# Attention stage of a decoder layer: the mask's addend made later, a second filler in eight steps, and the context's value projection in two column halves

## What was changed

The wait for the mask and the making of `mb`, `idb` and `rank` move from ahead of the loop on VectorE into its step 9. The first eight steps issue two fillers each instead of one. The value projection of the context was 8 products of 256 columns, one at every second step of steps 32 to 47, with one filler in each of the other steps; it becomes 16 products of 128 columns, one a step, and these steps have no filler.

```diff
@@ context_product
     if step < TOTAL_AT:
         at = step - CTX_AT
         return (0, at) if at >= 0 else None
-    at = step - (TOTAL_AT + 2)
-    if 0 <= at < KC:
-        return 1, at
-    at -= KC
-    return (2, at // 2) if 0 <= at < 2 * KC and at % 2 == 0 else None
+    group, k = divmod(step - (TOTAL_AT + 2), KC)
+    return (1 + group, k) if 0 <= group < CTX_GROUPS - 1 else None
@@ constants
+MASK_AT = 9
-CTX_AT, CTX_END = TOTAL_AT - KC, TOTAL_AT + 2 + 3 * KC
+CTX_AT, CTX_GROUPS = TOTAL_AT - KC, 4
+CTX_END = TOTAL_AT + 2 + (CTX_GROUPS - 1) * KC
@@ project_context, tensor engine
                 else:
-                    mm = pe.matmul(psC[:, 2 * C:2 * C + KV], cf[:, k].rearrange("p a c -> p (a c)"), wv[:, k, :],
+                    half = slice((i - 2) * KV // 2, (i - 1) * KV // 2)
+                    mm = pe.matmul(psC[:, 2 * C + half.start:2 * C + half.stop], cf[:, k].rearrange("p a c -> p (a c)"), wv[:, k, half],
                                    start=(k == 0), stop=(k == KC - 1))
-                if (i, k) == (2, KC - 1):
+                if (i, k) == (CTX_GROUPS - 1, KC - 1):
                     mm.then_inc(ctx_full, 1)
@@ the loop, tensor engine
                 if h < 2:
-                    fill(1, spare)
+                    fill(2, spare)
@@ ahead of the loop, vector engine
             for w in range(FIRST):
                 maxima(w)
-            dve.wait_ge(mask_in, 16)
-            dve.tensor_scalar(mb[:], mk[:], -MASKED, MASKED, ALU.mult, ALU.add)
-            dve.tensor_copy(idb[:], idf[:]).then_inc(fixed, 1)
-            for e in range(E):
-                dve.memset(rank[:, e:e + 1], float(E - e))
@@ the loop, vector engine
+                if step == MASK_AT:
+                    dve.wait_ge(mask_in, 16)
+                    dve.tensor_scalar(mb[:], mk[:], -MASKED, MASKED, ALU.mult, ALU.add)
+                    dve.tensor_copy(idb[:], idf[:]).then_inc(fixed, 1)
+                    for e in range(E):
+                        dve.memset(rank[:, e:e + 1], float(E - e))
```

## The computation

```python
x = x + attn(layernorm(x), ln_w, ln_b, Wq, Wk, Wv, Wo)     # self-attention, 8-bit activations, ternary weights
x = x + xattn(layernorm(x), ctx, ctx, w_q, w_k, w_v, w_out, mask)
x = x + ffn(layernorm(x), route_w, A, Bw)                   # one expert of 8, rank 16

def xattn(q, k, v, w_q, w_k, w_v, w_out, mask):             # ctx is (4, 64, 1024)
    query, key, value = q @ w_q.T, k @ w_k.T, v @ w_v.T     # key, value: 256 columns, 8 groups of 32
    scores = einsum('bghnd,bgsd->bghns', query, key) / 32 ** 0.5
    scores = where(mask, scores, finfo.min)                 # mask is (512, 64)
    out = einsum('bghns,bgsd->bghnd', softmax(scores), value)
    return out @ w_out.T
```

## Where the time went without the edit

| | before |
|---|---|
| time, median of 3 | 248.88 us (248.46 to 249.2) |
| the profiled execution | 249.22 us |
| its span, slowest core | 246.7 us (cores 1 and 6) |
| spans of cores 0 to 7 | 242.5, 246.7, 244.6, 242.6, 241.4, 244.7, 246.7, 245.5 us |
| mean granted TensorE clock of cores 0 to 7 | 0.992, 0.965, 0.979, 0.986, 1.000, 0.986, 0.971, 0.986 |
| busy on core 1: PE, DVE, ACT, POOL | 86%, 78%, 61%, 56% |

### Profiler output for the unedited kernel

How to read it: one execution, slowest core, us unless ns; L and a number is a source line. 1 busy time by engine, 2 the same in 40 slices (tenths; PEclk the granted TensorE clock), 3 DMA queues, 4 the chain that set the end, 5 groups by cost and what they waited for, 6 DMA issues and landing times.

```text
span 246.7 us, 5545 instructions; the slowest of 8 cores (241.4 to 246.7 us)
## 1 busy us (share of the span) xinstructions
PE 213.0 (86%) x2184; PEld 138.8 (56%) x2184; DVE 192.5 (78%) x387; ACT 150.2 (61%) x243; POOL 138.6 (56%) x186
## 2 busy tenths in 40 slices
PE   5504999999759879999999988699989999999983
PEld 2103757343433446767676657448989885665551
DVE  0799968999677668999988899687977545585864
ACT  2153988663666989979887978754456554233120
POOL 0073735555899899455667687233889839003130
PEclk9999999999995877999999999999999999999999
DMA  6899999500789520334243059691000000000004
GB/s 151 302 317 331 316 319 319 193 0 0 191 208 305 154 88 5 89 97 164 85 127 113 25 137 320 234 288 49 1 3 3 3 0 0 3 0 4 0 0 171
DMA packets 11613, 31.56 MB, mean 128 GB/s; under 512 B 4162, under 2 KB 4546, under 8 KB 10948
## 3 DMA queue, kind: packets, MB, share of 16 engines
q1 hardware_dynamic: 11008, 31.07, 40.6%
q10 hardware_dynamic: 580, 0.14, 0.3%
HBM read 30.14 MB, written 1.05 MB: 126 GB/s over the span
## 4 chain that ended last, share of the span: by engine, by line
PE 44%; DVE 15%; ACT 7%; issue 3%; DMA 3%; SPq 1%; DVEq 0%; ACTq 0%
PE a_psO L1194 10%; PE a_psM L1194 5%; DVE a_lo L1693 4%; PE a_psM L1102 4%; PE a_psS L1130 3%; DMA a_mk<-mask 3%; PE a_psM L1220 3%; ACT a_pt L1440 2%; PE a_psC L1194 2%; ACT a_junk L1451 2%; DVE a_nm L1689 2%; PE a_psO L108 1%; PE a_psS L1265 1%; DVE a_pt L1741 1%; PE a_psO L1147 1%
## 5 line engine op out<-in xcount | busy, mean ns | idle before, releaser
L1623 POOL TENSOR_TENSOR a_lo<-a_pt 128x512 f16<-128x512 f32 x40 | 44.0, 1120 | 18.4 <-ACT a_pt L1440 17.9
L1689 DVE TENSOR_REDUCE a_nm<-a_psM 128x1 f16<-128x512 f32 x60 | 39.9, 688 | 9.3 <-PE a_psM L1102 8.8
L1440 ACT ACTIVATE a_pt<-a_psS 128x512 f32<-128x512 f32 x64 | 36.9, 591 | 10.9 <-PE a_psS L1130 10.4
L1102 PE MATMUL a_psM<-a_st 96*128 96x512 f16 x60 | 24.4, 418 | 3.9 <-DVE a_nm L1689 3.3
L1130 PE MATMUL a_psS<-a_st 97*128 97x512 f16 x64 | 25.8, 403 | 2.2 <-ACT a_pt L1440 1.4
L1147 PE MATMUL a_psO<-heads,a_lo 128*128 128x33 f16 x256 | 25.4, 178 | 1.7 <-issue 1.7
L1145 PE MATMUL a_psO<-heads,a_pt 128*128 128x33 f16 x256 | 25.7, 179 | 0.3 <-DVE xt L1701 0.3
L1145 PEld LDWEIGHTS a_psO<-heads,a_pt 128*128 128x128 bf16 x256 | 22.1, 98 | 7.0 <-issue 2.4
L1146 PE MATMUL a_psO<-heads,a_pt 128*128 128x32 f16 x256 | 25.4, 178 | 0.0
L1146 PEld LDWEIGHTS a_psO<-heads,a_pt 128*128 128x128 bf16 x256 | 21.0, 98 | 4.3 <-issue 0.5
L1147 PEld LDWEIGHTS a_psO<-heads,a_lo 128*128 128x128 f16 x256 | 20.7, 96 | 0.0
(11 more groups left out here) (303 smaller groups left out, 658.9 us busy)
## 6 DMA issues: line engine op xcount, KB each, us to landing
p_raw_q<-wqT SPq DMA_DIRECT2D x8, 512.0 KB, 23.2
a_raw<-woT SPq DMA_DIRECT2D x8, 512.0 KB, 3.6
xt<-x SPq DMA_DIRECT2D x4, 512.0 KB, 8.9
Wo<-wo_nat SPq DMA_DIRECT2D x4, 512.0 KB, 21.7
a_raw<-wq SPq DMA_DIRECT2D x4, 512.0 KB, 5.5
a_pt<-wout SPq DMA_DIRECT2D x4, 512.0 KB, 8.0
a_raw<-wout SPq DMA_DIRECT2D x3, 512.0 KB, 11.4
p_nat_k<-wk_nat SPq DMA_DIRECT2D x1, 1024.0 KB, 12.8
```

What stands on the lines that cost most here:

```text
L1102: pe.matmul(bank[:], st[0:96, g % ST_RING, 1 + pr, t * P:(t + 1) * P], st[0:96, g % ST_RING, 0, :], start=True, stop=True).then_inc(m_full, 1)
L1440: act.activation(pt[:, h % 3, c, :], psS[step % 2][:], ACT.Exp).then_inc(s_free, 1)
L1623: ins = pool.tensor_tensor(lo[:, h % 3, c, :], pt[:, h % 3, c, :], pt_hi[h % 3][:, c, :], ALU.subtract)
L1689: dve.tensor_reduce(nm[:, g % 2, t, pr:pr + 1], bank_of(w)[0][:], AX.X, ALU.max, negate=True).then_inc(m_free, 1)
```

## Timing with the edit

New time over old: 0.9845, so faster.

The change took 245.57 us (median of 5 runs) beside 248.97 us for the kernel before: a ratio of 0.9845, 95% interval 0.9815 to 0.9876, about 1.6% faster. One of the five executions (257.36 us) is in the median but not in the ratio, since the cores of one die ran at a lower granted clock in it (0.89 to 0.92). Measured once more beside other kernels it was 0.9834, 0.9805 to 0.9863.

What follows compares the result with a forecast made beforehand. GpSimd, busy 7.80 of 8 us at the loop's head, was taken to limit the gain. The terms 1.7 + 1.5 - 0.8 + 0.2 = 2.6 us gave 246.3 us, 8 times in 10 between 244.0 and 248.7 us.

Steps and rivals of the forecast that it cites:

- The mask's wait is on the chain and worth 1.7 us: Head of the attention loop, core 1: taking VectorE's 1.27 us idle and 0.45 us addend off the chain saves about 1.7 us.
- The slow cores win another 1.5 us through the clock: Loop head: slow cores, granted 0.77 against core 4's 1.00, win 1.5 us of its 5.3 us lead beyond the wait.
- The second fillers cost 0.8 us: First eight steps: eight extra fillers at 0.16 us, 1.3 us if all on the chain, counted as 0.8 us lost.
- The column halves bring 0.2 us: Steps 32 to 47: 128-column products take 0.26 to 0.35 us, saving 1.4 us to none; 0.2 us counted.
- The way to the other side, GpSimd and ScalarE hold the head anyway: Loop head: removing the wait brings nothing, fillers cost their full 1.3 us, time 250.2 us; chance of slower 0.11.

## Review

### Why the time fell, and what of the prediction held

The prediction said 246.3 us, and 245.57 us was measured. The number was met, but for the greater part by a cause that the forecast did not have; that the terms it did have added up to nearly the same was luck.

**The main cause is when a block of TensorE's instructions arrives.** In the kernel before, TensorE stands still before its 1,320th matmul record, at about 150 us and near the end of the attention loop, for 0.8 to 1.9 us, because a 16 KB transfer of instructions starts late behind bulk weight loads. Sixteen matmuls of one column, whose results nobody reads, put where the change adds instructions, with nothing else changed, took 0.9871 (0.9837 to 0.9905) of the time; the whole change took 0.9834 (0.9805 to 0.9863) when it was measured again. Holding back three 512 KB loads, with TensorE's instructions unchanged, took 0.9885 (0.9846 to 0.9923). In these three the mean standstill fell from 1.5 us to 0.1 to 0.3 us, and the tail, from the last matmul for the maxima to the first filler behind the loop, from 19.0 to between 17.6 and 17.8 us. The tail less the standstill is 17.5 us on every core of every profiled execution (17.46 to 17.57 us, 88 cores), so nothing else changed in it. Parts of the change that left the standstill at a mean of 1.9 us brought little: mask and column halves took 0.9960 (0.9925 to 0.9995), mask and fillers 0.9937 (0.9912 to 0.9962).

In the first profiled execution of the change the standstill was gone on only four cores, with spans of 239.8 to 241.2 us. The other four still stood for 1.1 to 1.9 us, and their spans were 242.6 to 243.9 us, among them core 1, the slowest (1.3 us).

The time falls by more than the mean standstill, and not all of that is accounted for. The slowest core sets the time, and each core has its own wait: if every core of the kernel before lost its own, its slowest span would fall from 246.7 to 244.9 us, an estimate from its profiled execution, while the sixteen matmuls gained 3.2 us. The clock is a second part: from the standstill on core 1 was granted 0.85 from 150 to 154 us and 0.50 from 154 to 156 us, and took 6.1 us from the first filler behind the loop to the first output product; cores without a standstill took 4.4 us. But core 6, as slow in that execution, kept its clock there and took 4.0 us.

Point by point:

- *The mask's wait is on the chain and worth 1.7 us.* The wait was there (1.27 us idle, on the chain of waits), and it went. But the mask's addend moved alone took 0.9983 (0.9950 to 1.0017) of the time, about 0.4 us. The failed step is that a wait on the chain is worth its length. In that run five cores stood still again, at about 82 us, for 0.9 to 2.8 us before the matmul of step 8, until a small copy of row maxima had landed; it took 4.9 to 6.8 us from issue to landing, on DMA engines filled to 0.95 on core 1. The forecast did not have this copy. It named GpSimd as a bound and did not put it into the sum: where the copy was in time, GpSimd and ScalarE were busy for 7.84 to 8.00 of 8 us, but no run tested whether they hold the head.
- *The slow cores win another 1.5 us through the clock.* This failed. With the mask's addend moved alone core 1 was granted 1.00 instead of 0.77 from 70 to 78 us, but from 78 to 86 us only 0.64 instead of 0.81: its clock fell to 0.50 at 80.2 us, after TensorE had waited 1.0 us for ScalarE. With one-column matmuls for the second fillers the clock was 0.67 in that stretch, and the kernel still took 0.9849 (0.9799 to 0.9900). That core 4 ended 5.3 us ahead of the slowest was read as the worth of its head; but only 2.2 us of the distance to core 1 lay between the first maximum and step 32. Of the rest, 0.4 us lay ahead of it, 0.6 us in the tail, where core 1 stood still longer (1.9 against 1.3 us), and 2.1 us just behind the tail, where core 1's clock had fallen.
- *The second fillers cost 0.8 us.* As work they cost nothing that can be measured: alone they took 0.9985 (0.9949 to 1.0021). As eight more instructions they were needed: without them the change took 0.9960 (0.9925 to 0.9995), and with matmuls of one column in their place 0.9849.
- *The column halves bring 0.2 us.* The mechanism and the size of the product held: 0.31 us for 128 columns, estimated at 0.26 to 0.35 us. The stretch from the first value product to the last matmul for the maxima took 0.4 us less in every kernel that has the halves, so the 0.2 us was too small. Their eight more matmul records counted for more than that: mask and fillers without the halves took 0.9937 (0.9912 to 0.9962), the whole change 0.9834.
- *The way to the other side, GpSimd and ScalarE hold the head anyway.* Its outcome came nearly true, since moving the mask's addend brought almost nothing, though on five cores through the late copy; the fillers' cost did not come.

Shown are the place of the standstill in the instruction stream, that it ends 0.86 to 1.57 us behind an instruction transfer, and that it shrinks or goes either with sixteen more matmuls or with less bulk traffic. Not settled is why eight more records did not help (mean standstill 1.8 to 1.9 us) and sixteen did. The traces narrow it: the transfer takes 0.9 to 1.9 us, and no longer where TensorE stands still than where it does not, but it starts at TensorE's 1,268th to 1,319th matmul record in the kernels with none or eight more, at the 1,232nd to 1,281st in those with sixteen more (the first execution of the change apart, 1,224th to 1,309th), and at the 1,215th to 1,267th with the loads held back. No run tested other numbers, and the trace does not show when the transfer is asked for.

### What to carry to other kernels

When an edit changes the number of instructions of an engine, part of its effect may be when its instruction blocks arrive: look for an "issue" gap in the middle of like instructions, at the same count in every version, and run the old kernel with as many idle instructions added before crediting the edit. Hold bulk loads that nobody needs yet back while a small transfer has to get through, be it a block of instructions or a copy that the next step needs. A wait on the chain is worth only its distance to the next limit, and that can be a copy still under way as well as a busy engine. And profile more than one execution before reading a few tenths of a microsecond out of a stage: the head of the loop took 50.2 to 50.8 us in kernels that did not change its limits.

### What the runs showed of the hardware

The profile shows transfers of instructions on queue 8, 16,384 bytes each, 17 on the page of the kernel before, and these share the DMA engines with the bulk loads. With the DMA share at 0.98 to 1.00 on the cores shown, TensorE stood still for 0.6 to 4.0 us at one place of its stream, and went on 1.24 to 1.57 us after the transfer's end; with three bulk loads held back, which left a share of 0.00 on core 1 from 146 to 150 us, seven cores of eight did not stop. The Trainium skill, page "Runtime: NRT & Kernel Launch", section "Instruction fetch mechanics", states that an engine's instructions are refilled in blocks of 16 KiB, 256 instructions each, that the next block is fetched while the current one runs, and that the cost of crossing a block is mostly hidden. The size agrees with this case's transfers. That it is hidden does not hold for this case: here the measurement decides, and the crossing cost up to 4.0 us on one core; with sixteen idle matmuls, which cut its mean from 1.5 to 0.2 us, the kernel took 1.3% less time.

A copy of one row of row maxima took 1.7 to 7.4 us from issue to landing at one and the same place of the eleven profiled executions. On all 35 cores where TensorE stood there for over 0.5 us, it went on 0.09 us after the landing.
